# First stage of a routed transformer layer by Strassen's scheme, x added to the output by DMA

### What is the reference?

```python
q_emb = relu(cond @ W3 + b3)                      # 8 x 1024
xm    = (512 * x + x.sum(axis=1, keepdims=True)) * q_emb[:, None, :]
y     = relu(xm @ W2 + b2)                        # 8 x 512 x 1024: the first stage
idx   = sort(top_k(y @ w_router, 64))             # per batch
h     = rms_norm(y[idx]) * ln1_w
q, k, v = h @ wq + bq, h @ wk + bk, h @ wv + bv   # the next stage: V comes first
...                                               # attention, feed-forward, gate
y[idx] = gated
out   = x + y
```

### What was edited?

From batch 1 on, a pair of row tiles (256 rows) is multiplied by Strassen's scheme in Winograd's form: both halves of the rows, the contraction and the columns make 2 x 2 blocks, and seven products of 128 rows by 512 contraction by 512 columns replace eight. VectorE makes four sums of blocks of x for each pair, ScalarE and VectorE split all seven parts, and seven PSUM results are put together by ScalarE copies and VectorE additions. The differences of W2's blocks are made and split once, during batch 0. The bias enters PSUM through matmuls that contract four rows, two for each pair and eight for batch 0. The scores of six batches are selected in one pass (then two batches in a second pass), instead of two at a time. x is copied to the output from DRAM to DRAM, and y is added to it by an accumulating DMA that GpSimd issues, so GpSimd computes nothing there. The modulation of x moves mostly to ScalarE. The low parts of four of the eight V weight chunks are made by VectorE, and ScalarE's first PSUM copy of a pair stands ahead of the next pair's parts in odd pairs. Loops over batches are unrolled.

```diff
+PAIRS = 2 * (BATCH - 1)
+PRODUCTS = 7
+PARTS = PRODUCTS * PAIRS
+MEANS = 2 * (BATCH - 1)
+SLOTS = 8
+FIRST_ORDER = (3, 0, 1, 2)
+GROUP_HOME = ((0, 1), (0, 1), (2, 0), (1, 2), (0, 1), (2, 0), (1, 2), (0, 1))
+EARLY = 6
+V_HOME = (0, 2, 3, 1)
...
+            def copy_x(b, half):
+                at = bass.ds(b * SEQ + half * (SEQ // 2), SEQ // 2)
+                sp.dma_start(out[at, :], x_rows[at, :]).then_inc(d_x[b % 4], 16)
...
+            def y_chunk(kc, j, banks):
+                xk = [x0[:, j, kc, q, :] for q in range(2)]
+                for half, side in enumerate((FIRST_HALF, SECOND_HALF)):
+                    wt = side[kc // 4]
+                    three(bank(banks + half), xk, (wt[:, kc % 4, 0, :], wt[:, kc % 4, 1, :]), kc == 0, False)
...
+            def bias(b, sel, start, stop):
+                return nc.tensor.matmul(bank(b), bias_sel[:, sel, :], bias_r, start=start, stop=stop, skip_group_check=True)
...
+            PRODUCT_W = (W_T1, W_T3, W_B11, W_B21, W_BT, W_B22, W_T2)
+            def product(Pn, i):
+                c = 3 * (Pn % 2)
+                b = (c, c + 1, c + 2, 6, c + 1, c, c + 2)[i]
+                first = i < 4
+                pe.wait_ge(x_lo, KC + PRODUCTS * Pn + i + 1)
+                if Pn == 0 and i in (0, 1, 4, 6):
+                    pe.wait_ge(t_lo, {0: 2, 1: 4, 4: 8, 6: 6}[i])
+                if i == 0:
+                    if Pn == 0:
+                        pe.wait_ge(y_relu, 1)
+                    elif Pn == 1:
+                        pe.wait_ge(y_relu, 3)
+                    else:
+                        pe.wait_ge(y_part, 4 * (Pn - 2) + 3)
+                if i == 2:
+                    if Pn == 0:
+                        pe.wait_ge(y_relu, 2)
+                    elif Pn > 1:
+                        pe.wait_ge(y_part, 4 * (Pn - 2) + 4)
+                if i == 3:
+                    if Pn == 0:
+                        pe.wait_ge(y_relu, TT)
+                    else:
+                        pe.wait_ge(y_copy, 3 * (Pn - 1) + 2)
+                if i == 4:
+                    pe.wait_ge(y_part, 4 * Pn + 1)
+                if i == 6:
+                    pe.wait_ge(y_part, 4 * Pn + 2)
+                if i == 0:
+                    bias(b, 1, True, False)
+                if i == 2:
+                    bias(b, 0, True, False)
+                part = part_slot(PRODUCTS * Pn + i)
+                wt = PRODUCT_W[i]
+                for k in range(4):
+                    last = three(bank(b), (part[:, k, 0, :], part[:, k, 1, :]), (wt[:, k, 0, :], wt[:, k, 1, :]),
+                                 k == 0 and i in (1, 3), k == 3)
+                last.then_inc(x_used, 1)
...
+            for Pn in range(PAIRS):
+                for i in range(PRODUCTS):
+                    product(Pn, i)
+                    if Pn == PAIRS - 4 and i == 4:
+                        score_rows(0)
+                    if Pn == PAIRS - 2 and i in (1, 3, 5):
+                        spread_ranks((i - 1) // 2)
+                    if Pn == PAIRS - 1 and i in (1, 3, 5):
+                        routed_T((i - 1) // 2)
...
+            def part_hi(Q, i):
+                n = PRODUCTS * Q + i
+                act.wait_ge(x_mod, KC * (Q // 2 + 2))
+                if i in (0, 1, 5, 6):
+                    act.wait_ge(x_mix, 4 * Q + {0: 1, 1: 2, 6: 3, 5: 4}[i])
+                if n < SLOTS:
+                    act.wait_ge(y_mm, n // 2 + 1)
+                else:
+                    act.wait_ge(x_used, n - SLOTS + 1)
+                nc.scalar.activation(part_slot(n)[:, :, 0, :], part_source(Q, i), ACT.Copy).then_inc(x_hi, 1)
...
+            def copy_c(Pn):
+                act.wait_ge(x_used, PRODUCTS * Pn + 2)
+                s = 4 + 2 * Pn
+                act.wait_ge(y_score, s - 2)
+                for u in (s, s + 1):
+                    act.wait_ge(d_y[u % 4], 16 * (u // 4))
+                    act.wait_ge(d_out[u % 4], 16 * (u // 4))
+                nc.scalar.activation(z_tile(s + 1)[:, 512:D], bank(3 * (Pn % 2)), ACT.Copy).then_inc(y_copy, 1)
...
+            for Pn in range(PAIRS - 1):
+                b, odd = Pn // 2 + 1, Pn % 2 == 1
+                ahead, e = (odd and b + 2 < BATCH) or Pn == 0, b + 2 if odd else b + 1
+                if Pn > 0:
+                    copy_b(Pn - 1)
+                if odd and b + 1 < BATCH:
+                    x_sums(b + 1, (6, 7))
+                    x_mods(b + 1, range(4, KC))
+                if odd:
+                    copy_c(Pn)
+                part_hi(Pn + 1, 0)
+                part_hi(Pn + 1, 1)
+                if not odd:
+                    copy_c(Pn)
+                if Pn > 0:
+                    y_out(Pn - 1)
+                part_hi(Pn + 1, 2)
+                part_hi(Pn + 1, 3)
+                if ahead:
+                    x_sums(e, (0, 1))
+                copy_a(Pn)
+                part_hi(Pn + 1, 4)
+                if ahead:
+                    x_sums(e, (2, 3))
+                part_hi(Pn + 1, 5)
+                if ahead:
+                    x_mods(e, (0, 1))
+                part_hi(Pn + 1, 6)
+                if ahead:
+                    x_mods(e, (2, 3))
+                if not odd and b + 1 < BATCH:
+                    x_sums(b + 1, (4, 5))
+            routed(0)
+            copy_b(PAIRS - 2)
+            y_out(PAIRS - 2)
+            copy_c(PAIRS - 1)
+            routed(1)
+            routed_split(0)
...
-            def x_plus_y(b, j):
-                t = b * TT + j
-                pool.wait_ge(y_relu, t + 1)
-                pool.wait_ge(d_x[j], 16 * b + 16)
-                nc.gpsimd.tensor_tensor(xrow[:, j, :], xrow[:, j, :], y[:, j % 2, :], ALU.add).then_inc(out_row, 1)
+            def x_plus_y(s):
+                b, j = tile_of(s)
+                pool.wait_ge(y_relu, s + 1)
+                pool.wait_ge(d_x[b % 4], 32 * (b // 4) + 32)
+                pool.dma_start(out[bass.ds((b * TT + j) * P, P), :], z_tile(s), accum_op=ALU.add).then_inc(d_out[s % 4], 16)
...
+            def sum_s1(Q):
+                dve.wait_ge(x_mod, KC * (Q // 2 + 2))
+                after(dve, x_lo, KC + PRODUCTS * Q)
+                nc.vector.tensor_tensor(s1, quarter(Q, 1, 0), quarter(Q, 1, 1), ALU.add).then_inc(x_mix, 1)
+            def sum_s3(Q):
+                dve.wait_ge(x_mix, 4 * Q + 1)
+                nc.vector.tensor_tensor(quarter(Q, 1, 0), quarter(Q, 0, 0), quarter(Q, 1, 0), ALU.subtract).then_inc(x_mix, 1)
+            def sum_s2(Q):
+                dve.wait_ge(x_lo, KC + PRODUCTS * Q + 1)
+                nc.vector.tensor_tensor(s1, s1, quarter(Q, 0, 0), ALU.subtract).then_inc(x_mix, 1)
+            def sum_s4(Q):
+                dve.wait_ge(x_mix, 4 * Q + 3)
+                nc.vector.tensor_tensor(s4, quarter(Q, 0, 1), s1, ALU.subtract).then_inc(x_mix, 1)
+            def part_lo(Q, i):
+                n = PRODUCTS * Q + i
+                dve.wait_ge(x_hi, KC + n + 1)
+                part = part_slot(n)
+                nc.vector.tensor_tensor(part[:, :, 1, :], part_source(Q, i), as_f32(part[:, :, 0, :]),
+                                        ALU.subtract).then_inc(x_lo, 1)
+            def y_v(Pn):
+                dve.wait_ge(y_copy, 3 * Pn + 1)
+                z = z_tile(5 + 2 * Pn)[:, 512:D]
+                nc.vector.tensor_tensor(z, z, bank(3 * (Pn % 2) + 1), ALU.add).then_inc(y_part, 1)
+            def y_11(Pn):
+                dve.wait_ge(y_copy, 3 * Pn + 2)
+                z = z_tile(4 + 2 * Pn)[:, 0:512]
+                nc.vector.tensor_tensor(z, z, bank(3 * (Pn % 2) + 2), ALU.add).then_inc(y_part, 1)
+            def y_rest(Pn):
+                dve.wait_ge(y_copy, 3 * Pn + 3)
+                c = 3 * (Pn % 2)
+                z = z_pairs[Pn % 2][:, 512:1536]
+                nc.vector.tensor_tensor(z, z, pair(c), ALU.add).then_inc(y_part, 1)
+                dve.wait_ge(y_part, 4 * Pn + 1)
+                z = z_tile(5 + 2 * Pn)[:, 512:D]
+                nc.vector.tensor_tensor(z, z, bank(c + 2), ALU.add).then_inc(y_part, 1)
+            def score(s):
+                b, j = tile_of(s)
+                dve.wait_ge(y_relu, s + 1)
+                after(dve, y_score, s)
+                if s >= 2 * PAIRS:
+                    dve.wait_ge(h_sel, 1)
+                nc.vector.scalar_tensor_tensor(junk[:, 0:D], z_tile(s), 1.0, wr_row, ALU.mult, ALU.mult,
+                                               accum_out=sc[:, j, b:b + 1]).then_inc(y_score, 1)
...
             dve.wait_ge(d_cols, 16)
             for kc in range(KC):
                 modulation(kc)
-                x_chunks(0, 0, (kc,))
-            dve.wait_ge(d_bias, 16)
...
+            combo_sum(2)
+            combo_sum(3)
+            combo_lo(2)
+            combo_sum(4)
+            combo_lo(3)
+            combo_sum(5)
+            x_means(1, 0)
+            combo_lo(4)
+            combo_lo(5)
+            combo_sum(6)
+            combo_sum(7)
+            x_means(1, 1)
```

(197 more changed lines are left out.)

697 lines of the change are left out of this document (427 added, 270 removed).

### Where does the old version spend its time?

How to read it: one execution, slowest core, us unless ns; L and a number is a source line. 1 busy time by engine, 2 the same in 40 slices (tenths; PEclk the granted TensorE clock), 3 DMA queues, 4 the chain that set the end, 5 groups by cost and what they waited for, 6 DMA issues and landing times.

```text
span 1266.4 us, 18880 instructions
## 1 busy us (share of the span) xinstructions
PE 1234.0 (97%) x6960; PEld 1075.5 (85%) x6960; DVE 886.0 (70%) x1117; ACT 506.7 (40%) x823; POOL 462.5 (37%) x202
## 2 busy tenths in 40 slices
PE   7989999999999999999989999999999999999998
PEld 6868888888887888888868879999999999888886
DVE  3686775867768477777784569999888888544443
ACT  3443333242233144544453245555455555422220
POOL 3333333233348243343444443232222222544442
PEclk9999999999999999999999999999999999999999
DMA  8576455565644111111113243315232240342231
GB/s 283 187 236 217 165 199 199 178 209 198 233 174 167 54 54 64 50 50 66 50 50 117 100 166 134 134 67 200 76 126 113 89 152 16 109 159 97 99 99 66
DMA packets 50127, 164.72 MB, mean 130 GB/s; under 512 B 5392, under 2 KB 5520, under 8 KB 50064
## 3 DMA queue, kind: packets, MB, share of 16 engines
q1 hardware_dynamic: 41856, 133.96, 30.8%
q10 hardware_dynamic: 5712, 20.97, 4.2%
q0 software_dynamic: 2496, 8.91, 2.1%
HBM read 126.08 MB, written 37.75 MB: 129 GB/s over the span
## 4 chain that ended last, share of the span: by engine, by line
PE 84%; DVE 10%; issue 3%; ACT 2%; DMA 0%; ACTq 0%; SPq 0%; DVEq 0%; POOLq 0%; POOL 0%
PE psum L432 28%; PE psum L434 27%; PE psum L433 27%; PE psum L595 1%; DVE plain L1555 1%; DVE split L1784 1%; DVE split L1583 1%; DVE plain L1567 1%; ACT split L991 1%; DVE plain L1395 0%; DVE plain L1436 0%; DVE plain L1415 0%; DVE split L1400 0%; DMA plain<-wstream 0%; DVE small L1434 0%
## 5 line engine op out<-in xcount | busy, mean ns | idle before, releaser
L432 PE MATMUL psum<-split 128*128 128x512 f32 (+3 forms) x1936 | 660.5, 341 | 14.4 <-DVE plain L1415 4.8
L434 PE MATMUL psum<-split 128*128 128x512 f32 (+3 forms) x1936 | 649.6, 336 | 0.0
L433 PE MATMUL psum<-split 128*128 128x512 f32 (+3 forms) x1936 | 649.4, 335 | 0.0
L432 PEld LDWEIGHTS psum<-split 128*128 128x128 f32 x1936 | 368.5, 190 | 62.1 <-issue 10.6
L434 PEld LDWEIGHTS psum<-split 128*128 128x128 f32 x1936 | 368.3, 190 | 37.4
L433 PEld LDWEIGHTS psum<-split 128*128 128x128 f32 x1936 | 368.9, 191 | 33.1
L1239 POOL TENSOR_TENSOR split<-plain,split 128x1024 fp32r<-128x1024 f32 x60 | 148.2, 2479 | 109.6 <-ACT split L866 61.3
L1246 POOL TENSOR_TENSOR plain<-plain 128x1024 f32<-128x1024 f32 x32 | 109.2, 3411 | 214.2 <-ACT plain L887 206.7
L1354 POOL TENSOR_TENSOR split<-ffn_raw,split 128x1024 fp32r<-128x1024 f32 x30 | 76.0, 2534 | 233.8 <-ACT split L1140 233.8
L1822 DVE TENSOR_TENSOR m_parts<-plain,m_parts 128x512 fp32r<-128x512 f32 x32 | 68.6, 2150 | 84.6 <-ACT m_parts L1169 84.6
L1364 POOL TENSOR_TENSOR split<-down_raw,split 128x1024 fp32r<-128x1024 f32 x32 | 77.7, 2429 | 87.2 <-ACT split L1178 87.2
(11 more groups left out here) (135 smaller groups left out, 1290.1 us busy)
## 6 DMA issues: line engine op xcount, KB each, us to landing
plain<-wstream SPq DMA_DIRECT2D x60, 512.0 KB, 3.5
ffn_raw<-wstream SPq DMA_DIRECT2D x30, 1024.0 KB, 6.7
plain<-x_t SPq DMA_DIRECT2D x64, 256.0 KB, 2.7
plain<-x_rows SPq DMA_DIRECT2D x32, 512.0 KB, 5.2
out<-plain SPq DMA_DIRECT2D x32, 512.0 KB, 4.1
down_raw<-wstream SPq DMA_DIRECT2D x32, 512.0 KB, 3.4
y_middle<-plain ACTq DMA_DIRECT2D x16, 512.0 KB, 2.7
y_first<-plain ACTq DMA_DIRECT2D x8, 512.0 KB, 5.8
```

The costliest lines, as they stand in the source:

```text
L432: nc.tensor.matmul(out_ap, w_hl[0], x_hl[0], start=start, stop=False, skip_group_check=True)
L433: nc.tensor.matmul(out_ap, w_hl[0], x_hl[1], start=False, stop=False, skip_group_check=True)
L434: return nc.tensor.matmul(out_ap, w_hl[1], x_hl[0], start=False, stop=stop, skip_group_check=True)
```

### How long did it take before?

| | before |
|---|---|
| time, median of 3 runs | 1269.62 us (1268.25 to 1269.69) |
| profiled execution, its own time | 1268.64 us |
| its span in the profile | 1266.4 us |
| granted TensorE clock, mean | 0.997 |
| PE busy | 1234.0 us, 97% of the span, 6960 matmuls |
| VectorE (DVE) busy | 886.0 us, 70% |
| ScalarE (ACT) busy | 506.7 us, 40% |
| GpSimd (POOL) busy | 462.5 us, 37% |
| the chain that ended last, by engine | PE 84%, DVE 10%, issue 3%, ACT 2%, POOL 0% |

### What was expected?

TensorE was taken to bound the first stage: 1269.6 - 31.8 (fewer matmuls) + 1.8 (batch 0 bias) + 4 (selection) + 2 (hand-over) = about 1246; with parts ahead perhaps absorbing some, 1244 us, range 1233 to 1259.

### Faster or slower?

The edit hardly moved the run time (+0.33%).

The changed kernel takes 1274.11 us (median; 1270.59 to 1275.73) against 1269.64 us before: the ratio is 1.0033, with a 95% interval of 1.0017 to 1.0050. It is slower by a third of a per cent, where 1244 us had been forecast. The profiled execution took 1275.73 us, with a span of 1273.9 us against 1266.4 us.

A forecast was written before the change was run, and what follows sets the result against it.

The forecast's parts named there:

- The count of matmuls: First stage: 10 fewer matmuls in each of 14 pairs save 31.8 us; eight bias matmuls in batch 0 cost 1.8 us.
- The price of a bias matmul: Bias on TensorE: each matmul costs a full 512 columns, 0.227 us, although it contracts only four rows.
- that fits: Pairs: VectorE's work of about 13.5 us, and about as much on ScalarE, fits a new period of 19.5 us.
- Parts made a pair ahead: Pairs: parts made up to a pair ahead let the work fit and may absorb some of the added waiting.
- The wait before batch 1: Before batch 1's first tile: the 4.8 us wait stays roughly the same size, with weight differences and modulation there.
- The pair with the selection: Six-batch selection: six rounds, about 10 us, push one pair's VectorE work past its period, queuing bank-freeing additions; 4 us allowed.
- The hand-over to V: End of the pairs: with four scores after the last additions, the hand-over gets 2 us longer.
- The way named as the strongest to a slower kernel: ScalarE-VectorE copy, split and addition chain stretches every pair past 21.8 us, say 22.5, giving about 1282 us; slower 0.08.
- The other way named: Accumulating stores hold the two output buffers, stretching every pair past 21.8 us, to about 1282 us; slower 0.08.

The follow-up runs named there:

- the other edits: Changed kernel with bias matmuls over 128 rows, the bank addition ahead of scores and rounds, and the last scores first, all together: 1264.46 us, ratio 0.9962.
- the fastest kernel: Changed kernel with bias over 128 rows, bank addition ahead, last scores first, two odd-pair modulations moved from ScalarE to VectorE: 1258.98 us, ratio 0.9924.

### Why was the prediction wrong?

**The main cause.** Strassen's scheme did take about 30 us of matmuls from TensorE, but TensorE then waited for ScalarE and VectorE. In the changed kernel these two do more serial work for each pair of row tiles, in a fixed order that hands over between them several times, and it comes late: two pairs took 41.4 us. TensorE's own work for them is 40.7 us with the bias matmuls of four rows and 39.0 us with these filled up to 128 rows, yet with the bias reshaped alone two pairs still took 41.3 us. Reordering and dividing the two engines' arithmetic, with the bias reshaped, brought two pairs to 39.1 us on average and the kernel from 1274.1 to 1259.0 us (ratio to the kernel before 0.9924, interval 0.9906 to 0.9941), so the scheme does gain once these two engines keep up. That is half of the 30 us between the measured time and the forecast; the other half is under "What stays open".

**The ledger.** In the two traces the matmuls that fell away and the bias matmuls at their ordinary price give -30.0 us. Against it stand: 31 runs of bias matmuls at 0.40 us over that price, +12.5; TensorE's waits of over 0.3 us between 13 and 460 us, 6.5 us before and 20.5 us after, +14.0; and 52 matmuls at the lower clock instead of 15, 0.2 us each, +7.4. The sum is +3.9; the spans differ by +7.5, and the other 3.6 us are not assigned.

**The count of matmuls** in the products (10 fewer in each of 14 pairs, 8 more for the bias of batch 0) was right. The whole kernel has 140 fewer and not 132, as the new selection also needs 8 fewer transposes of scores.

**The price of a bias matmul was mis-sized.** It had been taken as one ordinary matmul of 512 columns. Contracting four rows between matmuls that contract 128, it adds 0.64 us. With zeros in the other 124 rows it adds 0.23 us. Two or three in a row pay the 0.40 us only once, so it is paid for going to four rows and back and not for each matmul. The Trainium skill, "TensorEngine Tiling (Array Packing)", section "Key Properties", says that a change of tiling mode drains TensorE; the trace would fit that, but that a matmul of four rows is such a change no run here shows. Still this alone was not what held the time: reshaped alone, it returned about 1 us of the 12.5 us, because TensorE then waited 31.1 us in all instead of 20.5. With ScalarE and VectorE out of the way it was worth 4.1 us.

**The step that failed: comparing busy time with the period.** VectorE's work for a pair was added up to about 13.5 us, ScalarE was given "about as much", and against a period of 19.5 us "that fits" was concluded. VectorE's prices were right to a few per cent, and ScalarE's mean too (13.7 us). But VectorE's splits waited for ScalarE's high parts, and its additions for ScalarE's copies, and the load is uneven: in odd pairs ScalarE also sums and modulates the next batch, so it was busy 17.9 us of 21.1 there and 9.6 of 20.4 in even pairs. The last of a pair's seven products (product 6, counted from 0) needs a PSUM bank that VectorE frees with an addition. In an odd pair 143.77 to 155.57 = 11.8 us passed from ScalarE's first copy out of PSUM to the end of that addition, while products 2 to 5, which run meanwhile, keep TensorE busy for about 11.5; in the even pair behind it, it was 9.0 us. Parts made a pair ahead, on which the prediction counted, do not help, since it is the additions that free the banks which are late. Moving that one addition ahead of a score, a split and the selection's rounds returned about 6 us and took pairs 1 to 9 to TensorE's own 20.35 us; having VectorE make two of ScalarE's four modulations there returned a further 5 us on top of the other edits.

**The wait before batch 1** was to stay about the same. Its 4.8 us are gone from there, but the first pair waits 3.0 us in its middle for the addition that frees the bank of product 4, eight matmuls at the lower clock follow, and the pair takes 25.1 us instead of 20.35.

**The pair with the selection** had been given 4 us. It took 26.8 us instead of some 20.4, 6.4 us more, 3.7 us of waiting and ten matmuls at the lower clock behind it among them. The mechanism was named rightly: the addition queued behind the rounds, and with it ahead of them the pair took 21.1 us, though the pair behind it grew from 23.8 to 26.1.

**The hand-over to V**, the next stage, had been given 2 us and took 7 us: from the last matmul of the pairs to the last spread of ranks (the matmuls that pass the selection's result on) 34.7 us instead of 27.7. Four scores of the last tiles, a split and two scores of picked rows stand in VectorE's order ahead of the selection, and GpSimd's splits beside them stretch several from 1.2 to over 3 us. With the last scores first the stretch fell to 31.6 us and the time by about 4 us. A TensorE that arrives there earlier waits longer: in the fastest kernel (1259.0 us) its pairs ended 5.5 us before those of the same kernel with four-row bias matmuls, and it waited 6.7 us for the scores instead of 4.3.

**The way named as the strongest to a slower kernel**, the copy, split and addition chain stretching every pair past 21.8 us to 22.5, was the right chain with too large a size. It did not reach 21.8 us on average (20.9 in pairs 1 to 9), and that much was enough, with the rest, to take the gain. The chance given to slower, 0.08, was tied to a pair past 21.8 us; that several smaller losses might add up was not priced. The other way named, accumulating stores that hold the output buffers, does not show: no wait of ScalarE or VectorE in the pairs ended with such a store.

**What stays open.** Even the best of these kernels is 15 us above the forecast. TensorE's waits in it add up to 20.6 us, as much as in the changed kernel, but they no longer stand in pairs 1 to 9: 5.2 us are in the first pair, 2.1 ahead of a spread of ranks, 3.2 in the last pair and 6.7 for the scores at the hand-over. The first pair takes 26.5 us and the one with the rank spreads 26.1, and the hand-over 32.7 instead of 27.7. These are readings of the trace alone; no run took them away. Nor was it tried whether the slower landing of x has a share; it ended 2.9 us of ScalarE's waits in the changed kernel and 7.5 in the best one.

### What carries over to other kernels?

When a change takes work from the engine that bounds a stage, do not stop at comparing the others' busy time with the new period; follow the longest chain that passes between them within one period, in their program order, and see which operation frees a buffer for the bounding engine. Put that operation first, ahead of work that has a whole period's time, and spread periodic extra work over all periods. Removing one loss alone may return nothing when another stands right behind it, so test them together and singly.

### What did the runs show of the hardware?

- A matmul of four contracted rows between matmuls of 128 costs 0.64 us, and 0.23 us when its operands are filled with zeros to 128 rows. The excess of 0.40 us is paid once for a run of adjacent ones, of one, two or three.
- Some waits cost twice: after five of the changed kernel's waits, of 1.3 to 5.4 us, TensorE's matmuls ran at a spacing of 0.427 us, the lower level of the granted clock (1.2 GHz), for 7 to 10 matmuls, about 0.2 us lost on each. In the 20 us slices with such a wait the mean granted clock fell to 0.83 to 0.92. Not every wait did it: with the bias over 128 rows five waits of 1.5 to 2.1 us in odd pairs were followed by no slow matmul.
- A router score on VectorE (1024 columns, two tensor inputs) takes 1.22 us alone and 3.2 us while GpSimd subtracts beside it:

```profile
382.79 2.23 DVE L1782 SCALAR_TENSOR_TENSOR plain<-plain 128x1024 bf16<-128x1024 f32 x1
...
385.13 3.23 DVE L1782 SCALAR_TENSOR_TENSOR plain<-plain 128x1024 bf16<-128x1024 f32 x1
...
391.58 1.21 DVE L1782 SCALAR_TENSOR_TENSOR plain<-plain 128x1024 bf16<-128x1024 f32 x1
```

```profile
379.19 11.39 POOL L1497 TENSOR_TENSOR split<-plain,split 128x1024 fp32r<-128x1024 f32 x4 [14.06 <-DVE split L1976]
```

These are VectorE and GpSimd of the changed kernel: the score that starts when GpSimd is done, at 390.6 us, is back at 1.21 us. The Trainium skill, "GPSIMD Engine Reference", section "Specifications", says that GpSimd shares its SBUF interfaces with VectorE, and that VectorE's instructions with two inputs from SBUF contend there; the trace agrees, with 3.2 us against 1.2.
- An accumulating DMA of 512 KB to the output took 8.5 us from issue to landing (median) where the plain store before took 4.1, and loads of x of 256 KB took 6.2 us instead of 2.7. Which of the added transfers slows them was not tried.
